# Vertical neighbour sum of a Laplacian: from one GpSimd add and one VectorE multiply-add to two VectorE multiply-adds, in seven of eight batches

## Chip, cores and metric

One core of a Trainium2 chip. The metric is the device time of one execution in microseconds; before the change it is 1092.33 us, the median of 3 runs (1091.39 to 1097.08).

## What is computed

A block with two residual steps over x of shape 8 x 512 x 512 (batch, row, column), in f32:

```python
x = x + attn(cond(x, weights[subject]))        # einsum per batch, then an RWKV attention
y = x                                          # 8 x 512 x 512
lap_x = left + right - 2 * y                   # neighbours in the last axis, reflected at the edges
lap_y = above + below - 2 * y                  # neighbours in the row axis, reflected at the edges
du = zX * lap_x + zY * lap_y + zR * y * (1 - y)   # zX, zY, zR: one number for each batch
x = x + moe(du)                                # router over 8 experts, capacity 512, two layers each
```

The change concerns lap_y alone: the term zY * (above + below).

## The kernel before, in words

**Layout.** A batch's 512 rows lie on 128 partitions, four rows to a partition (KT = 4). The tile x1h holds a batch's x after attention as six row blocks of 512 columns: blocks 1 to 4 are the partition's own rows, block 0 is the row above its first and block 5 the row below its last, copied from the neighbouring partitions by DMAs of SyncE (halo_above, halo_below, L417 to L423; semaphore s_halo). For row block r, the row is x1h[:, r + 1], the one above x1h[:, r] and the one below x1h[:, r + 2].

**Order of the work.** The program is written out by hand for every engine, in attention_bodies (L358): body(b) for b from 0 to 9, each engine with its own body function and its own fixed order, tied by semaphores. In body(b) TensorE makes batch b's projections V, K and R (project, L497), then the output product of batch b-1 (output_product, L519), then the gate projection of batch b, with the transposes and router logits of batch b-2 between its matmuls, then batch b's attention in four chunks, with the first product of batch b+1 between them. So three batches are under way at a time, and the Laplacian of batch b-2 is worked on beside the projections of batch b, for b from 2 to 7. Below, "the stage of batch b" is this part of body(b).

**How projections are fed.** Each projection has 4 tiles of 12 matmuls; tile t (0 to 15 over the four projections) needs three steps before it: ScalarE scales hs (h_scaled, L879), VectorE adds the shifted part (mixed_tile, L1175), ScalarE rounds the result to mix_hi (mix_high, L889), VectorE subtracts to get mix_lo (mixed_low, L1181), for which TensorE waits. mix_hi and mix_lo are rings of 4 tiles. VectorE also normalizes batch b-1's attention output (normalize, L1369 and L1374) and makes z_lo (L1362), whose fourth chunk output_product waits for (s_zlo). ScalarE makes the deviations (L1087, L1089); the K projection's second bank waits for the last of them (s_sd).

**The Laplacian.** VectorE's laplacian(b, n), L1191 to L1209, does one row block r = LAP_ORDER[n] of batch b: left plus right (L1200), the two edge columns (L1201), the product of ScalarE's linear factor (lap_factor, L947, semaphore s_lq) with y (L1203), plus zX times the horizontal sum (L1205), plus zY times the vertical sum into du (L1208). The vertical sum itself comes from GpSimd: vertical(b, n), L1574 to L1595, with two buffers in turn. It counts up s_lv, for which L1208 waits. In VectorE's body(b) the order is: mixed tiles 4 to 7 with low parts 4 and 5, z_lo 0, normalize, **laplacian 0**, low 6, low 7, tiles and low parts 8 and 9, z_lo 1, normalize, tiles 10 and 11, **laplacian 1**, low 10, low 11, z_lo 2, tiles 12 and 13, **laplacian 2**, z_lo 3, low 12, low 13, tiles 14 and 15, **laplacian 3**, low 14, low 15, then residual (L1237) for batch b-1. Tiles 0 to 3 are made at the end of body(b-1). In GpSimd's body(b) the four sums come first, released by the end of batch b-1's attention (the first two) and by VectorE's L1208 of two rows earlier (the others); then r_decay (L1606) and the scatters of batch b-2 (L1625).

**The last two batches.** Batch 6 has no stage of projections left: its laplacian calls stand between the chunks of batch 7's attention (L1490, one to a chunk, behind the chunk's masks L1328, k_decay L1334 and normalize), with tiles of their own (lh_alt in xw, lv_alt and lq_alt in hs, du_alt in xw). GpSimd adds for it behind the scatters of batch 5: sums 0 and 1 ahead of r_decay 3, sums 2 and 3 behind. Batch 7 (laplacian_row, laplacian_sum) has a form of its own with GpSimd sums, in another order of rows.

**SyncE.** Before it loads x of batch b-1 into x1h (L440), it waits for the Laplacian of batch b-2 to have finished with x1h: s_lap, s_lv, s_lq, and for its store.

Of the kernel before, what the change touches and what calls it, by code (L numbers as in the profile page):

```python
# [98 lines left out]
def build(nc, x, subj, zxyr, wcond, maa, wproj, wo, decay_heads, decay_rows, bonus, ln_wb, router_w,  # L99
# [3 lines left out]
    with ctx:  # L103
# [9 lines left out]
        def sem(name):  # L113
            return ctx.enter_context(nc.semaphore(name))
# [154 lines left out]
        s_wv = sem("s_wv")  # L269
        s_x1 = sem("s_x1")  # L270
        s_lap = sem("s_lap")
        NR = 32
        RT_BANK, RT_SHIFTED, RT_COUNT, RT_PREFIX = 1, 3, 8, 22
        s_rt = sem("s_rt")
# [103 lines left out]
        def _(sp):  # L378
# [50 lines left out]
            def body(b):  # L429
                if is_last(b - 1):  # L430
                    sp.wait_ge(s_proj, 16 * B)
                    for e in range(2):
                        load_weights(sp, Step(0, 0), e)
                if (b - 1).exists():

                    wait(sp, s_lap, (b - 2).at(20, 20))
                    wait(sp, s_lv, (b - 2).at(4, 4))
                    wait(sp, s_lq, (b - 2).at(4, 4))
                    wait(sp, s_store, (b - 2).at(16, 16))
                    sp.dma_start(x1h[:, 1:KT + 1, :],  # L440
                                 x[bass.ds((b - 1).index(), 1)].rearrange("a (p r) t -> (a p) r t", r=KT)
                                 ).then_inc(s_resid, 16)
                if b.exists() and (b + 1).exists():
                    load_xw(b + 1)
                if is_last(b - 1):
                    sp.wait_ge(s_x1, (b - 1).at(4, 1))
                    halo_above(b - 1)
                    sp.wait_ge(s_x1, (b - 1).at(4, 2))
                    sp.dma_start(x1h[P - 1:P, KT + 1, :], x1h[P - 1:P, KT - 1, :]).then_inc(s_halo, 16)
                    sp.wait_ge(s_x1, (b - 1).at(4, 3))  # L450
                    halo_below(b - 1)
                    sp.wait_ge(s_x1, (b - 1).at(4, 4))
                    store(b - 1)
                elif (b - 1).exists():
                    sp.wait_ge(s_x1, (b - 1).at(4, 4))
                    store(b - 1)
                    halo_above(b - 1)
                    halo_below(b - 1)
                    sp.dma_start(x1h[0:1, 0, :], x1h[0:1, 2, :]).then_inc(s_halo, 16)
                    sp.dma_start(x1h[P - 1:P, KT + 1, :], x1h[P - 1:P, KT - 1, :]).then_inc(s_halo, 16)  # L460
# [677 lines left out]
        def _(dve):  # L1138
# [52 lines left out]
            def laplacian(b, n):  # L1191
                r = LAP_ORDER[n]
                y = x1h[:, r + 1, :]
                s = b.index()
                lhr, lvr, lqr = lh_of(b)[:, n % 2, :], lv_of(b)[:, n % 2, :], lq_of(b)[:, n % 2, :]
                if n == 0:
                    after_attention(dve, b + 1)
                    if is_before_last(b):
                        dve.wait_ge(s_x1, b.at(4, 4))
                dve.tensor_tensor(lhr[:, 1:D - 1], y[:, 0:D - 2], y[:, 2:D], ALU.add).then_inc(s_lap, 1)  # L1200
                dve.tensor_scalar(lhr[:, 0:D:D - 1], y[:, 1:D - 1:D - 3], 2.0, None, ALU.mult).then_inc(s_lap, 1)  # L1201
                dve.wait_ge(s_lq, b.at(4, n + 1))
                dve.tensor_tensor(lqr, lqr, y, ALU.mult).then_inc(s_lap, 1)  # L1203
                dve.wait_ge(s_lap, b.at(20, 5 * n + 3))
                dve.scalar_tensor_tensor(lqr, lhr, zs[:, 0, bass.ds(s, 1)], lqr, ALU.mult, ALU.add).then_inc(s_lap, 1)  # L1205
                dve.wait_ge(s_lap, b.at(20, 5 * n + 4))
                dve.wait_ge(s_lv, b.at(4, n + 1))
                dve.scalar_tensor_tensor(du_of(b)[:, r, 0:D], lvr, zs[:, 1, bass.ds(s, 1)], lqr, ALU.mult,  # L1208
                                         ALU.add).then_inc(s_lap, 1)  # L1209

            def laplacian_row(b, n):
# [12 lines left out]
            def laplacian_sum(b, n):  # L1224

                r = LAST_SUMS[n]
                dve.wait_ge(s_lap, b.at(20, 16))
                dve.wait_ge(s_lv, b.at(4, n + 1))
                dve.scalar_tensor_tensor(du[:, r, 0:D], lv_of(b)[:, n, :], zs[:, 1, B - 1:B], du[:, r, 0:D], ALU.mult,
                                         ALU.add).then_inc(s_lap, 1)  # L1230

# [338 lines left out]
        def _(pool):  # L1570
# [2 lines left out]

            def vertical(b, n):  # L1574

                if is_last(b):
                    r = LAST_SUMS[n]
                    if n == 0:
                        pool.wait_ge(s_lap, 20 * (B - 1))
                        pool.wait_ge(s_x1, b.at(4, 3))  # L1580
                    elif n == 1:
                        pool.wait_ge(s_halo, b.at(96, 80))
                    elif n == 2:
                        pool.wait_ge(s_x1, b.at(4, 4))
                    else:
                        pool.wait_ge(s_edge, 1)
                else:
                    r = LAP_ORDER[n]
                    pool.wait_ge(s_halo, b.at(96, 96))
                    if n == 0:  # L1590
                        after_attention(pool, b + 1)
                    if n >= 2:
                        pool.wait_ge(s_lap, b.at(20, 5 * (n - 2) + 5))
                pool.tensor_tensor(lv_of(b)[:, n if is_last(b) else n % 2, :], x1h[:, r, :], x1h[:, r + 2, :],  # L1594
                                   ALU.add).then_inc(s_lv, 1)  # L1595

            def r_decay(b, c):

# [29 lines left out]
            def body(b):  # L1628
                now, before, last = b.exists(), (b - 1).exists(), (b - 2).exists()
                lap = last and now  # L1630
                if lap:
                    vertical(b - 2, 0)
                    vertical(b - 2, 1)
                if lap:
                    vertical(b - 2, 2)
                if lap:
                    vertical(b - 2, 3)
                if now and not before:
                    store_zeros()
                if is_last(b - 1):  # L1640
                    scatter(b - 2)
                    for n in range(KT):
                        vertical(b - 1, n)
                if is_last(b - 2):
                    scatter(b - 2)
                if not now:
                    return
                r_decay(b, 1)
                r_decay(b, 2)
                if lap:  # L1650
                    scatter(b - 2)
                if is_last(b):
                    vertical(b - 1, 0)
                    vertical(b - 1, 1)
                r_decay(b, 3)
                if is_last(b):
                    vertical(b - 1, 2)
                if is_last(b):
                    vertical(b - 1, 3)

            attention_bodies(body)

# [59 lines left out]
```

## Time and profile before

| what | value |
|---|---|
| median of 3 runs | 1092.33 us (1091.39 to 1097.08) |
| the profiled execution, its own time | 1093.02 us |
| its span | 1090.9 us, mean granted TensorE clock 0.957 |
| TensorE matmul busy | 973.0 us, 89% |
| VectorE busy | 721.6 us, 66% |
| ScalarE busy | 502.0 us, 46% |
| GpSimd busy | 186.9 us, 17% |
| chain that ended last | TensorE 64%, VectorE 14%, ScalarE 9%, issue 5%, DMA 4%, GpSimd 1% |

Times in the trace count from the start of the span. The profiled execution is one of its own; its time is 2.1 us above its span and 0.7 us above the median of the runs. A batch's body takes 99 to 100 us (windows of that length show the same instruction counts), the experts follow from about 877 us on. PE is TensorE, DVE VectorE, ACT ScalarE, POOL GpSimd, SP SyncE; L12 is line 12.

### The profile page before, as it was taken

To read this page: it belongs to the slowest core of one execution; us is meant where nothing else is said; L and a number is where in the kernel's file an instruction comes from. 1 tells how busy PE (TensorE), PEld (TensorE's weight loads), DVE (VectorE), ACT (ScalarE), POOL (GpSimd) and SP (SyncE) were. 2 spreads that over 40 slices of the span, in tenths; PEclk is the share of its full clock that TensorE was granted. 3 is DMA by queue.
4 is the path that set the end of the run, shared out by engine and by line. 5 is a ranking of instruction groups with operands and counts; after the bars stand their busy time and mean duration, and the time that the engine had idled before them with its cause. 6 is when DMAs were issued, how large, how long until landed. Compare 5 with 4: busy or idle time off the path is not lost.

```text
span 1090.9 us, 18290 instructions
## 1 busy us (share of the span) xinstructions
PE 973.0 (89%) x7232; PEld 732.9 (67%) x7232; DVE 721.6 (66%) x1413; ACT 502.0 (46%) x807; POOL 186.9 (17%) x134
## 2 busy tenths in 40 slices
PE   6889999989999999999999999999668389999992
PEld 2665786668667767766775677677446278888882
DVE  2775853793888489577938884894697645575641
ACT  3754742663375347337623743573361144444520
POOL 0003010110210031021101101210312203343522
PEclk9899999999999999999999999999787589999997
DMA  7018303002301410230032014102511274758643
GB/s 267 21 38 341 127 1 137 1 1 99 116 1 39 136 41 1 78 136 2 1 118 96 1 40 136 40 1 97 194 40 58 81 248 88 241 125 251 109 56 38
DMA packets 38978, 99.32 MB, mean 91 GB/s; under 512 B 5890, under 2 KB 6146, under 8 KB 34802
## 3 DMA queue, kind: packets, MB, share of 16 engines
q1 hardware_dynamic: 30034, 70.82, 18.8%
q0 software_dynamic: 8864, 27.40, 10.2%
q8 instruction: 55, 0.90, 0.3%
q14 instruction: 25, 0.20, 0.1%
HBM read 58.23 MB, written 35.78 MB: 86 GB/s over the span
## 4 chain that ended last, share of the span: by engine, by line
PE 64%; DVE 14%; ACT 9%; issue 5%; DMA 4%; POOL 1%; SPq 1%; ACTq 0%; DVEq 0%; POOLq 0%
PE bank L485 14%; PE bank L487 14%; PE bank L486 14%; PE bank L494 8%; DMA xw<-in_wcond 3%; PE bank L578 3%; PE bank L610 2%; PE bank L669 2%; PE bank L655 2%; DVE mixed_even L1175 2%; DVE mix_lo L1181 2%; ACT mix_hi L889 2%; ACT mixed_even L879 1%; PE bank L792 1%; DVE mixed_odd L1175 1%
## 5 line engine op out<-in xcount | busy, mean ns | idle before, releaser
L485 PE MATMUL bank<-mix_hi,p_hi 128*128 128x512 f32 x384 | 157.1, 409 | 20.8 <-ACT kr L928 11.6
L487 PE MATMUL bank<-mix_hi,p_lo 128*128 128x512 f32 x384 | 150.8, 393 | 0.0
L486 PE MATMUL bank<-mix_lo,p_hi 128*128 128x512 f32 x384 | 150.4, 392 | 0.0
L494 PE MATMUL bank<-xw 128*128 128x512 f32 x224 | 104.8, 605 | 4.5 <-DMA xw<-in_wcond 4.5
L485 PEld LDWEIGHTS bank<-mix_hi,p_hi 128*128 128x128 f32 x384 | 72.6, 189 | 43.0 <-issue 14.8
L1328 DVE TENSOR_TENSOR att<-bank,decay 128x512 f32<-128x512 f32 x128 | 81.3, 681 | 22.3 <-PE bank L610 18.0
L1670 POOL DMA_INDIRECT out_rows<-res,tok_i x32 | 68.7, 2145 | 141.9 <-DVE res L1545 134.6
L1594 POOL TENSOR_TENSOR att<-x1h 128x512 f32<-128x512 f32 x28 | 43.9, 1579 | 250.0 <-DVE du L1208 158.4
L487 PEld LDWEIGHTS bank<-mix_hi,p_lo 128*128 128x128 f32 x384 | 72.5, 189 | 15.9
L486 PEld LDWEIGHTS bank<-mix_lo,p_hi 128*128 128x128 f32 x384 | 72.6, 189 | 12.7
L1606 POOL TENSOR_TENSOR rdec<-kr,rpow 128x512 f32<-128x512 f32 x24 | 31.3, 1329 | 288.7 <-ACT zt L924 199.2
L494 PEld LDWEIGHTS bank<-xw 128*128 128x128 f32 x224 | 39.7, 189 | 51.3 <-issue 41.0
L1181 DVE TENSOR_TENSOR mix_lo<-mixed_odd,mix_hi 128x512 fp32r<-128x512 f32 x64 | 57.9, 905 | 14.9 <-ACT mix_hi L889 14.9
L889 ACT ACTIVATE mix_hi<-mixed_even 128x512 fp32r<-128x512 f32 x64 | 40.4, 631 | 52.9 <-DVE mixed_even L1175 26.4
L879 ACT ACTIVATE mixed_even<-hs,maa_not 128x512 f32<-128x512 f32 x64 | 46.0, 718 | 40.1 <-DVE mix_lo L1181 39.9
L1175 DVE SCALAR_TENSOR_TENSOR mixed_even<-hs,maa_sb,mixed_even 128x512 f32<-128x512 f32 x64 | 52.7, 824 | 15.3 <-ACT mixed_even L879 15.2
L964 ACT ACTIVATE rdec<-bank 128x512 f32<-128x512 f32 x28 | 16.6, 597 | 97.8 <-PE bank L550 97.8
L1263 DVE TENSOR_TENSOR lg<-bank,rb_sb 128x32 f32<-128x32 f32 x8 | 1.5, 192 | 89.6 <-PE bank L578 89.6
L485 PE MATMUL bank<-wo_hi,z_hi 128*128 128x512 f32 x128 | 52.2, 408 | 9.0 <-issue 9.0
L485 PE MATMUL bank<-p_hi,mix_hi 128*128 128x512 f32 x128 | 54.4, 425 | 5.7 <-DVE mix_lo L1181 5.7
L1374 DVE SCALAR_TENSOR_TENSOR zt<-yc,lnwb,zt 128x128 f32<-128x128 f32 x128 | 55.1, 493 | 0.0
L1175 DVE SCALAR_TENSOR_TENSOR mixed_odd<-hs,maa_sb,mixed_odd 128x512 f32<-128x512 f32 x64 | 53.9, 843 | 1.0
(182 smaller groups left out, 2196.4 us busy)
## 6 DMA issues: line engine op xcount, KB each, us to landing
w_raw<-in_w SPq DMA_DIRECT2D x16, 1024.0 KB, 10.7
slots<-du POOLq DMA_DIRECT2D x8, 1032.0 KB
rows_sb<-slots SPq DMA_DIRECT2D x8, 1032.0 KB, 4.8
xw<-in_x SPq DMA_DIRECT2D x32, 256.0 KB, 2.9
xw<-in_wcond SPq DMA_DIRECT2D x32, 256.0 KB, 3.6
x1h<-in_x SPq DMA_DIRECT2D x8, 1024.0 KB, 5.0
out_rows<-x1h SPq DMA_DIRECT2D x8, 1024.0 KB, 6.2
x1h<-x1h SPq DMA_DIRECT2D x16, 224.0 KB, 4.2
```

What stands on the lines that cost most here:

```text
L485: pe.matmul(dst, lhs_hi, rhs_hi, start=start, stop=False)
L486: pe.matmul(dst, lhs_hi, rhs_lo, start=False, stop=False)
L487: return pe.matmul(dst, lhs_lo, rhs_hi, start=False, stop=stop)
L494: last = pe.matmul(dst[:], xw[:, 0, r, m * P:(m + 1) * P], xw[:, 1, r, :], start=r == 0, stop=r == KT - 1)
L879: act.activation(mixed[t % 2][:], hs[:, tt, 1:T + 1], ACT.Copy, scale=maa_not[:, p, tt:tt + 1]).then_inc(s_scaled, 1)
L889: act.activation(mix_hi[:, t % RING, :], mixed[t % 2][:], ACT.Copy).then_inc(s_mhi, 1)
L1175: dve.scalar_tensor_tensor(m, hs[:, tt, 0:T], maa_sb[:, p, tt:tt + 1], m, ALU.mult, ALU.add).then_inc(s_mixed, 1)
L1181: dve.tensor_tensor(mix_lo[:, t % RING, :], mixed[t % 2][:], mix_hi[:, t % RING, :].bitcast(F32), ALU.subtract).then_inc(s_mix, 1)
L1328: dve.tensor_tensor(att[:, i, :], HIGH[i][:], decay[:, i, :, :].rearrange("p h q -> p (h q)"), ALU.mult).then_inc(s_mask, 1)
L1374: dve.scalar_tensor_tensor(z_chunk(zt, c)[:, g], yc[:, c % 2, g * P:(g + 1) * P].rearrange("p (q r) -> p r q", r=KT), lnwb[:, 1, g:g + 1], ...
L1594: pool.tensor_tensor(lv_of(b)[:, n if is_last(b) else n % 2, :], x1h[:, r, :], x1h[:, r + 2, :], ALU.add).then_inc(s_lv, 1)
L1670: pool.indirect_dma_start(out, bass.IndirectOffsetOnAxis(tok_i[:, e, r:r + 1], 0), res[:, e, r, :], None, compute_op=ALU.add).then_inc(s_a ...
```

## The change

In batches 0 to 6 GpSimd no longer adds the rows above and below. VectorE instead multiplies the row above by zY and adds it to the running sum, and then does the same with the row below, into du. The second of these waits for the first by a new semaphore, s_up_row. The wait on s_halo moves to VectorE (it was there already in batches 0 to 5). SyncE's wait on s_lv goes. The last batch keeps its GpSimd sums; its waits on s_lv count from zero, as no other batch counts it up.

```diff
@@ SyncE, body
                     wait(sp, s_lap, (b - 2).at(20, 20))
-                    wait(sp, s_lv, (b - 2).at(4, 4))
                     wait(sp, s_lq, (b - 2).at(4, 4))
@@ VectorE, laplacian
-                lhr, lvr, lqr = lh_of(b)[:, n % 2, :], lv_of(b)[:, n % 2, :], lq_of(b)[:, n % 2, :]
+                lhr, lqr = lh_of(b)[:, n % 2, :], lq_of(b)[:, n % 2, :]
                 if n == 0:
                     after_attention(dve, b + 1)
                     if is_before_last(b):
                         dve.wait_ge(s_x1, b.at(4, 4))
+                        dve.wait_ge(s_halo, b.at(96, 96))
...
                 dve.wait_ge(s_lap, b.at(20, 5 * n + 4))
-                dve.wait_ge(s_lv, b.at(4, n + 1))
-                dve.scalar_tensor_tensor(du_of(b)[:, r, 0:D], lvr, zs[:, 1, bass.ds(s, 1)], lqr, ALU.mult,
+                dve.scalar_tensor_tensor(lqr, x1h[:, r, :], zs[:, 1, bass.ds(s, 1)], lqr, ALU.mult,
+                                         ALU.add).then_inc(s_up_row, 1)
+                dve.wait_ge(s_up_row, b.at(4, n + 1))
+                dve.scalar_tensor_tensor(du_of(b)[:, r, 0:D], x1h[:, r + 2, :], zs[:, 1, bass.ds(s, 1)], lqr, ALU.mult,
                                          ALU.add).then_inc(s_lap, 1)
@@ VectorE, laplacian_sum (last batch)
-                dve.wait_ge(s_lv, b.at(4, n + 1))
+                dve.wait_ge(s_lv, n + 1)
@@ GpSimd, vertical: the branch for all batches but the last is gone
-                    r = LAP_ORDER[n]
-                    pool.wait_ge(s_halo, b.at(96, 96))
-                    if n == 0:
-                        after_attention(pool, b + 1)
-                    if n >= 2:
-                        pool.wait_ge(s_lap, b.at(20, 5 * (n - 2) + 5))
@@ GpSimd, body
-                if lap:
-                    vertical(b - 2, 0)
-                    vertical(b - 2, 1)
-                if lap:
-                    vertical(b - 2, 2)
-                if lap:
-                    vertical(b - 2, 3)
...
                 if lap:
                     scatter(b - 2)
-                if is_last(b):
-                    vertical(b - 1, 0)
-                    vertical(b - 1, 1)
                 r_decay(b, 3)
-                if is_last(b):
-                    vertical(b - 1, 2)
-                if is_last(b):
-                    vertical(b - 1, 3)
```

## Rows read from the trace of the kernel before

**Rows 1.** The page: engines' busy time; the group of GpSimd's sums into att.

```profile
PE 973.0 (89%) x7232; PEld 732.9 (67%) x7232; DVE 721.6 (66%) x1413; ACT 502.0 (46%) x807; POOL 186.9 (17%) x134
...
L1594 POOL TENSOR_TENSOR att<-x1h 128x512 f32<-128x512 f32 x28 | 43.9, 1579 | 250.0 <-DVE du L1208 158.4
```

**Rows 2.** Timeline of TensorE, batch 5's stage: start, duration (us), engine, line, operation, [idle].

```profile
516.23 0.50 PE L485 MATMUL bank<-mix_hi,p_hi 128*128 128x512 f32 x1 [1.53 <-ACT sq L1089]
...
521.12 0.49 PE L485 MATMUL bank<-mix_hi,p_hi 128*128 128x512 f32 x1
...
527.94 0.47 PE L485 MATMUL bank<-mix_hi,p_hi 128*128 128x512 f32 x1 [1.11 <-ACT kr L928]
...
539.01 0.39 PE L487 MATMUL bank<-mix_hi,p_lo 128*128 128x512 f32 x1
540.79 0.47 PE L485 MATMUL bank<-wo_hi,z_hi 128*128 128x512 f32 x1 [1.40 <-issue]
```

**Rows 3.** Timeline of VectorE in the same stage.

```profile
502.40 1.57 DVE L1175 SCALAR_TENSOR_TENSOR mixed_even<-hs,maa_sb,mixed_even 128x512 f32<-128x512 f32 x1 [0.32 <-ACT mixed_even L879]
503.90 1.78 DVE L1175 SCALAR_TENSOR_TENSOR mixed_odd<-hs,maa_sb,mixed_odd 128x512 f32<-128x512 f32 x1
...
518.92 0.75 DVE L1205 SCALAR_TENSOR_TENSOR att<-rdec,zs,att 128x512 f32<-128x512 f32 x1
519.71 0.75 DVE L1208 SCALAR_TENSOR_TENSOR du<-att,zs 128x512 f32<-128x512 f32 x1
520.38 0.68 DVE L1181 TENSOR_TENSOR mix_lo<-mixed_even,mix_hi 128x512 fp32r<-128x512 f32 x1
520.98 1.79 DVE L1181 TENSOR_TENSOR mix_lo<-mixed_odd,mix_hi 128x512 fp32r<-128x512 f32 x1
...
540.01 0.68 DVE L1362 TENSOR_TENSOR z_lo<-zt,z_hi 128x512 fp32r<-128x512 f32 x1
...
551.25 2.48 DVE L1237 TENSOR_TENSOR x1h<-bank,x1h 128x512 f32<-128x512 f32 x4 [3.70 <-DMA x1h<-in_x]
```

**Rows 4.** Timeline of GpSimd in the same stage.

```profile
502.13 2.99 POOL L1594 TENSOR_TENSOR att<-x1h 128x512 f32<-128x512 f32 x2 [14.55 <-PE bank L669]
520.60 1.61 POOL L1594 TENSOR_TENSOR att<-x1h 128x512 f32<-128x512 f32 x1 [15.48 <-DVE du L1208]
```

**Rows 5.** Timeline of VectorE in batch 1's stage, which has no Laplacian.

```profile
117.11 0.75 DVE L1175 SCALAR_TENSOR_TENSOR mixed_even<-hs,maa_sb,mixed_even 128x512 f32<-128x512 f32 x1 [0.32 <-ACT mixed_even L879]
```

**Rows 6.** Timeline of ScalarE in batch 5's stage.

```profile
505.77 0.63 ACT L889 ACTIVATE mix_hi<-mixed_odd 128x512 fp32r<-128x512 f32 x1 [1.07 <-DVE mixed_odd L1175]
...
515.54 0.63 ACT L1089 ACTIVATE sq<-sq 128x512 f32<-128x512 f32 x1
```

**Rows 7.** Timeline of VectorE in the attention of batch 7.

```profile
779.45 0.75 DVE L1205 SCALAR_TENSOR_TENSOR hs<-xw,zs,hs 128x512 f32<-128x512 f32 x1
785.49 1.67 DVE L1208 SCALAR_TENSOR_TENSOR xw<-hs,zs 128x512 f32<-128x512 f32 x1 [5.29 <-POOL hs L1594]
787.08 0.68 DVE L1328 TENSOR_TENSOR att<-bank,decay 128x512 f32<-128x512 f32 x1
...
792.66 2.43 DVE L1374 SCALAR_TENSOR_TENSOR zt<-yc,lnwb,zt 128x128 f32<-128x128 f32 x4
...
802.09 1.50 DVE L1374 SCALAR_TENSOR_TENSOR zt<-yc,lnwb,zt 128x128 f32<-128x128 f32 x4
```

**Rows 8.** Timelines of TensorE and of GpSimd in the attention of batch 7.

```profile
788.50 0.65 PE L632 MATMUL bank<-v_sb,kdec 128*32 128x32 f32 x32 [7.30 <-DVE kdec L1334]
...
784.11 2.48 POOL L1594 TENSOR_TENSOR hs<-x1h 128x512 f32<-128x512 f32 x2
```

**Rows 9.** Busy time, PEclk (granted clock), DMA share, GB/s of one window behind it.

```profile
812.00:829.30 17.30, 10.60 (x53) 10.13 (x52) 11.70 (x36) 6.09 (x12) 0.00 (x0) 0.64 0.18 62
```

**Rows 10.** The chain that ended last (start, us, what), in bodies 5 and 8.

```profile
558.62 0.79 PE bank L578 x8
...
817.27 1.84 PE bank L578 x8
```

More of the change, by code:

```diff
@@ L271, in build @@
         s_lap = sem("s_lap")
+        s_up_row = sem("s_up_row")
         NR = 32
@@ L1574, in vertical @@
             def vertical(b, n):
-                if is_last(b):
-                    r = LAST_SUMS[n]
-                    if n == 0:
[L1579 to L1586, printed above, removed]
-                else:
-                    r = LAP_ORDER[n]
-                    pool.wait_ge(s_halo, b.at(96, 96))
-                    if n == 0:
-                        after_attention(pool, b + 1)
-                    if n >= 2:
-                        pool.wait_ge(s_lap, b.at(20, 5 * (n - 2) + 5))
-                pool.tensor_tensor(lv_of(b)[:, n if is_last(b) else n % 2, :], x1h[:, r, :], x1h[:, r + 2, :],
-                                   ALU.add).then_inc(s_lv, 1)
+                r = LAST_SUMS[n]
+                if n == 0:
+                    pool.wait_ge(s_lap, 20 * (B - 1))
+                    pool.wait_ge(s_x1, b.at(4, 3))
+                elif n == 1:
+                    pool.wait_ge(s_halo, b.at(96, 80))
+                elif n == 2:
+                    pool.wait_ge(s_x1, b.at(4, 4))
+                else:
+                    pool.wait_ge(s_edge, 1)
+                pool.tensor_tensor(lv_of(b)[:, n, :], x1h[:, r, :], x1h[:, r + 2, :], ALU.add).then_inc(s_lv, 1)
             def r_decay(b, c):
@@ L1651, in body @@
                     scatter(b - 2)
-                if is_last(b):
-                    vertical(b - 1, 0)
-                    vertical(b - 1, 1)
                 r_decay(b, 3)
-                if is_last(b):
-                    vertical(b - 1, 2)
-                if is_last(b):
-                    vertical(b - 1, 3)
             attention_bodies(body)
```

## The prediction

> **What bounds the kernel now.** I read the page first: TensorE is busy for 973.0 of 1090.9 us, VectorE for 721.6, GpSimd for 186.9 [rows 1]. TensorE is the frame, so any gain is a gap in its matmuls that closes, and any loss a gap that opens. GpSimd's sums into att take 1.58 us each [rows 1]; 24 of those 28 belong to batches 0 to 5 and go, the last batch's four stay; batch 6's four (into hs) go too. How they stand to the other engines only the timelines show, so I went to these, engine by engine.
>
> First TensorE, in the stage where batch 5's projections run beside the Laplacian of batch 3 [rows 2]. A matmul follows the last by 0.23 us. The K projection starts its second group at 516.23, 1.53 us late, released by ScalarE's L1089. Its third tile starts at 521.12, just as VectorE's low part ends (520.38 + 0.68 = 521.06 [rows 3]). R begins at 527.94, 1.11 us of it a wait for ScalarE. R's last matmul starts at 539.01, and the output product, which could follow at 539.24, starts at 540.79. The view calls that wait "issue", but z_lo's last tile ends at 540.01 + 0.68 = 540.69 [rows 3], 0.10 us before. It does so, within 0.01 us, in all six such stages (batches 2 to 7). So the output product starts when VectorE gets there, and from 514 to 547 us VectorE has no gap. **VectorE bounds this stage**, though its mean share is 66%.
>
> Then VectorE's own rows [rows 3]. Four stand out: two L1175 of 1.57 and 1.78 us, and two L1181 of 1.79 us (one shown). The same L1175 takes 0.75 us in batch 1, which has no Laplacian beside it [rows 5], the plain L1181 takes 0.68 to 0.69. GpSimd's rows [rows 4] tell why: its sums run at 502.13 to 505.12 (two) and at 520.60 (one), exactly over the long instructions; the fourth, at 533.15, lies in the same way over the low part that starts at 533.52 and takes 1.79 us like the one shown. Each of the six stages has these four. An instruction of VectorE that reads two SBUF tensors stands still while GpSimd adds. The Trainium skill, SBUF — State Buffer, "SBUF: two separate sides", says the same: the port pair is an exclusive lock, and the loser blocks; the trace agrees, with 1.57 us for 0.75.
>
> **The change, part by part, batches 0 to 5.** Times are for the stage shown; minus is earlier.
> 1. Removed: the GpSimd sums. VectorE gets back 1.57 - 0.75 = 0.82 and 1.78 - 0.75 = 1.03, together 1.85 us, at tiles 2 and 3, and 1.79 - 0.69 = 1.10 us twice, at tiles 7 and 11 [rows 3, 5].
> 2. Added: one scalar_tensor_tensor a row, like L1205 in form (0.75 us). What counts is the pitch: L1205 at 518.92 to L1208 at 519.71 is 0.79 us, since the second waits for the first; L1208 to the next is 0.67 [rows 3]. The added one waits and is waited for: 0.79. Here a rule speaks otherwise. The Trainium skill, VectorE: DVE Perf Modes, "The DRAIN you can't avoid", says that a semaphore after each instruction costs nothing extra; by that the addition would be 0.67 and the gain summed below 2.4 us larger. The trace does not agree, 0.79 against 0.67, and the row decides.
> 3. Does the first 1.85 us travel? The next link is ScalarE: mix_hi at 505.77 waited 1.07 us for the long mixed_odd [rows 6]. From there to L1089's end at 515.54 + 0.63 = 516.17 it has one gap, of 0.27 us, for a VectorE row that itself waits on ScalarE. No other input is late: TensorE has used each ring slot, or finished V (514.0; the mix_hi that needs it would start at 514.2). So ScalarE's part shifts by 1.85, the K projection loses its wait of 1.53, and z_hi, on which VectorE's next block hangs, shifts too.
> 4. Along VectorE, each step from the last: at the first Laplacian -1.85; behind it +0.79 = -1.06 (low part 6: K's third tile starts 1.06 earlier, with a new wait of some 0.6 us); behind low part 7 -2.16; second Laplacian -1.37; low part 11 -2.47; third Laplacian -1.68. Then comes z_lo's last tile: **the output product starts 1.68 us earlier in each stage**. TensorE itself is through with R some 1.4 us earlier, since R's third tile waits for low part 10 (-1.37), so z_lo still decides.
> 5. The fourth Laplacian lies behind that: -0.89. It delays nothing: the gate projection's tiles are ready over 10 us ahead, and the load into x1h, issued after it, lands 0.89 earlier; residual, which waits 3.70 us for that load [rows 3], then ends ahead of the first transpose that needs it. Cover left: some 2 us; if it went, du's transposes in TensorE would wait. Costed at nothing. The dropped SP wait on s_lv costs nothing: it stands behind one on s_lap that came later.
> Six stages: 6 x 1.68 = 10.1 us.
>
> **Batch 6** sits in the last attention stage. VectorE's L1205 runs at 779.45 and L1208 only at 785.49, after 5.29 us of waiting for GpSimd, whose sum stood in its queue behind four scatters [rows 7, 8]; TensorE waits 7.30 us for kdec, at 788.50 [rows 8]. After: L1205, added one, L1208 at 779.45, 780.24, 781.03, next mask at 781.70 for 787.08: -5.38. The sum beside zt (four L1374 in 2.43 us for 1.50 [rows 7]) goes: -0.93. Two more Laplacians before the last masks add 0.79 each: -4.73. The fourth is hidden: it ends about 807.8, and z_lo behind it waits for ScalarE until 808.1. The new wait on s_halo finds rows that were copied in the stage before. So 4.7 us.
>
> POOL's queue: without the sums r_decay(3) stands directly behind the scatters, but waits for TensorE, as before; nothing gained. In the last batch the sums remain.
>
> **Sum.** 10.1 + 4.7 = 14.8 us. The profiled execution took 1093.02 us (span 1090.9 and 2.1 around it): 1078.2. Its time is 0.7 above the median, 1092.33: **1077.5**. Own range 1074 to 1081: 0.67 for 0.79 gives 2 to 3 us below; 0.5 us a stage lost in ScalarE gives 3 above.
>
> **Rivals.**
> A. *The clock*. In the last attention stage and behind it TensorE stands much and its granted clock is 0.64 in 812 to 829 [rows 9], a mixture of the 1.2 and 2.4 GHz levels. Eight L578 take 1.84 us there, 0.79 in a stage of full clock [rows 10]. With 5 us of standing gone the clock may stay up there: the stretch has four such groups, 4.2 us, hence 1073.3. Against: the stretch keeps its other waits, and the clock can fall elsewhere instead.
> B. *ScalarE holds the early gain*. If the 1.85 us is lost between tiles 3 and 6, say by the mix_hi that needs the whole of V, a stage changes by +0.79 x 3 - 2.20 = +0.17, six by +1.0; with batch 6's -4.7 it is 1088.6. Against: its single gap of 0.27 [rows 6].
> C. *Slower: VectorE is full*. If the long rows were not GpSimd's doing, z_lo's last tile comes 3 x 0.79 = 2.37 us later, six times 14.2; batch 6 still gives 5.38 - 1.58 = 3.8: +10.4, 1102.7. It decides from the point where less than 1.7 of a stage's 4.05 us (1.85 + 1.10 + 1.10) come back. For: VectorE has no gap in this stretch. Against: the four overlaps and batch 1's 0.75 [rows 4, 5]. The Trainium skill, Perfetto Trace Analysis, "Optimizing Scalar/DVE Operations", holds that work may well leave a saturated VectorE, even for GpSimd, though the shared port may spoil it; by its first half C is right, by its second the forecast.
> D. *No effect*, 1092: the sums would have to be off every path. Against: the 5.29 us.
>
> **How the numbers follow.** Forecast 0.77, A 0.12, B 0.07, C 0.03, D 0.01. About 0.5% (5.5 us) is what a measurement of this kernel can tell from no change. Faster: forecast and A, 0.89, and the part of B in which the early gain is lost only by half, 0.01: 0.90. Same: rest of B and D, 0.07. Slower: 0.03. The range takes the forecast's own, most of A below and half of the way to B above: 1071 to 1085.
>
> **What would show it.** Per stage four VectorE rows at 0.69 to 0.75 for 1.57 to 1.79, and four new ones at 0.75 us with a pitch of 0.79; K's wait for L1089 gone, a small one at its third tile; output product still 0.1 us behind z_lo's last tile, 37.2 us after V's start instead of 38.9; batch period 1.7 shorter; GpSimd 40 us less busy; kdec's wait of 7.3 us down to about 2. It would be wrong if long rows remain without GpSimd beside them, if the early shift is gone by the first Laplacian, or if the transfer into x1h comes to hold residual.

## Result and profile after

The change makes the kernel 1.2% faster: 1078.65 us (median of 4 runs, 1077.34 to 1081.74) against 1091.86 us for the kernel before (4 runs), a ratio of 0.9878 with a 95% interval of 0.9847 to 0.9909. The forecast was 1077.5. The profiled execution took 1077.34 us, its span is 1075.5 us (before 1090.9), so 15.4 us of span went.

The page of the kernel after: engines' busy time, and the shares of the chain that ended last.

```profile
PE 973.8 (91%) x7232; PEld 734.7 (68%) x7232; DVE 717.5 (67%) x1441; ACT 500.7 (47%) x807; POOL 144.8 (13%) x106
...
PE 63%; DVE 18%; ACT 8%; issue 4%; DMA 4%; SPq 1%; POOL 1%; ACTq 0%; DVEq 0%; POOLq 0%
```

TensorE does the same 973 us in a shorter span [rows 1]. VectorE has 28 instructions more and is nevertheless busy for 4 us less: that is the first sign that the sums cost more on VectorE, which they held up, than the second multiply-add does. GpSimd is busy for 42 us less.

Now the stage of batch 5, to be laid beside [rows 2]. V starts at 495.60 here and at 501.89 before. Timeline of TensorE, kernel after.

```profile
508.20 0.39 PE L485 MATMUL bank<-mix_hi,p_hi 128*128 128x512 f32 x1
...
513.75 0.50 PE L485 MATMUL bank<-mix_hi,p_hi 128*128 128x512 f32 x1 [0.60 <-DVE mix_lo L1181]
...
519.52 0.47 PE L485 MATMUL bank<-mix_hi,p_hi 128*128 128x512 f32 x1
...
526.04 0.50 PE L485 MATMUL bank<-mix_hi,p_hi 128*128 128x512 f32 x1 [0.80 <-DVE mix_lo L1181]
...
531.39 0.39 PE L487 MATMUL bank<-mix_hi,p_lo 128*128 128x512 f32 x1
532.86 0.47 PE L485 MATMUL bank<-wo_hi,z_hi 128*128 128x512 f32 x1 [1.08 <-issue]
```

The 1.53 us wait of K's second group is gone (508.20), and a smaller one of 0.60 us has come at its third tile (513.75). R starts (519.52) 23.92 us after V; before it was 26.05. The output product starts at 532.86, 37.26 us after V, for 38.90 before. Timeline of VectorE in the same stage, to be laid beside [rows 3].

```profile
496.12 0.75 DVE L1175 SCALAR_TENSOR_TENSOR mixed_even<-hs,maa_sb,mixed_even 128x512 f32<-128x512 f32 x1 [0.32 <-ACT mixed_even L879]
496.79 0.75 DVE L1175 SCALAR_TENSOR_TENSOR mixed_odd<-hs,maa_sb,mixed_odd 128x512 f32<-128x512 f32 x1
...
510.76 0.75 DVE L1206 SCALAR_TENSOR_TENSOR att<-rdec,zs,att 128x512 f32<-128x512 f32 x1
511.55 0.75 DVE L1208 SCALAR_TENSOR_TENSOR att<-x1h,zs,att 128x512 f32<-128x512 f32 x1
512.34 0.75 DVE L1211 SCALAR_TENSOR_TENSOR du<-x1h,zs,att 128x512 f32<-128x512 f32 x1
513.01 0.69 DVE L1181 TENSOR_TENSOR mix_lo<-mixed_even,mix_hi 128x512 fp32r<-128x512 f32 x1
513.61 0.69 DVE L1181 TENSOR_TENSOR mix_lo<-mixed_odd,mix_hi 128x512 fp32r<-128x512 f32 x1
...
532.07 0.69 DVE L1365 TENSOR_TENSOR z_lo<-zt,z_hi 128x512 fp32r<-128x512 f32 x1
...
544.17 2.48 DVE L1240 TENSOR_TENSOR x1h<-bank,x1h 128x512 f32<-128x512 f32 x4 [3.76 <-DMA x1h<-in_x]
```

The two tiles that took 1.57 and 1.78 us take 0.75 each, the low part that took 1.79 takes 0.69. The added multiply-add (L1208) costs its forecast pitch: 510.76, 511.55, 512.34 are 0.79 us apart. z_lo's last tile ends at 532.76, again 0.10 us before the output product, so VectorE still bounds the stage, and residual's wait for the load is what it was, 3.76 us for 3.70.

Counted from V's start, the shift of each step in this stage, forecast and measured:

| step | forecast | measured |
|---|---|---|
| VectorE, first Laplacian starts | -1.85 | -1.86 |
| low part 6 | -1.06 | -1.08 |
| second Laplacian starts | -2.16 | -2.13 |
| behind second Laplacian (low 10) | -1.37 | -1.33 |
| third Laplacian starts | -2.47 | -2.43 |
| z_lo's last tile ends | -1.68 | -1.65 |
| low part 14 | -0.89 | -0.85 |
| output product starts | -1.68 | -1.63 |

All six stages have the last value within 0.03 us. V to next V takes 97.3 us for 98.9 before.

The last attention, to be laid beside [rows 7, 8]. Timeline of VectorE, kernel after.

```profile
767.75 0.75 DVE L1206 SCALAR_TENSOR_TENSOR hs<-xw,zs,hs 128x512 f32<-128x512 f32 x1
768.53 0.75 DVE L1208 SCALAR_TENSOR_TENSOR hs<-x1h,zs,hs 128x512 f32<-128x512 f32 x1
769.32 0.75 DVE L1211 SCALAR_TENSOR_TENSOR xw<-x1h,zs,hs 128x512 f32<-128x512 f32 x1
769.99 0.68 DVE L1331 TENSOR_TENSOR att<-bank,decay 128x512 f32<-128x512 f32 x1
...
775.58 1.47 DVE L1377 SCALAR_TENSOR_TENSOR zt<-yc,lnwb,zt 128x128 f32<-128x128 f32 x4
```

Timeline of TensorE there, kernel after.

```profile
771.42 0.66 PE L632 MATMUL bank<-v_sb,kdec 128*32 128x32 f32 x32 [1.95 <-DVE kdec L1337]
```

The 5.29 us that VectorE waited for GpSimd are gone, the mask follows the row at once, normalize takes 1.47 us for 2.43, and TensorE waits 1.95 us for kdec where it waited 7.30.

**Where the 15.4 us of span are.** The six stages: 1.61 to 1.64 us each, 9.7 in all. The last attention (output product of batch 6 to that of batch 7): 89.71 before, 85.89 after, 3.8 us. The rest, 1.8 us, lies outside what was changed: V of batch 2 starts 1.0 us earlier (204.71 and 203.70); the batches from V to V take 98.92 us before, but two of them 99.34 and 99.93, and 97.30 after, one of them 97.72, another 1.0 us; and behind the last attention it is 0.2 us longer. These are differences of two single executions. The two named parts make 13.5 us, the medians of the runs differ by 13.2, and the forecast had 14.8. That the 15.4 us of span lie nearer to the forecast than the 13.5 do is chance.

### The profile page after: what moved, and what is told of

Its sections match the earlier page's. It is cut to its first block, busy times and chain, and to the rows that moved or that the text cites. A ratio compares the mean times of both kernels' runs of the same rounds, so it can differ in the third digit from the quotient of the medians.

```text
span 1075.5 us, 18234 instructions
## 1 busy us (share of the span) xinstructions
PE 973.8 (91%) x7232; PEld 734.7 (68%) x7232; DVE 717.5 (67%) x1441; ACT 500.7 (47%) x807; POOL 144.8 (13%) x106
## 4 chain that ended last, share of the span: by engine, by line
PE 63%; DVE 18%; ACT 8%; issue 4%; DMA 4%; SPq 1%; POOL 1%; ACTq 0%; DVEq 0%; POOLq 0%
PE bank L485 14%; PE bank L487 13%; PE bank L486 13%; PE bank L494 8%; PE bank L578 3%; DMA xw<-in_wcond 3%; PE bank L669 2%; PE bank L610 2%; ACT mix_hi L889 2%; DVE mixed_even L1175 2%; PE bank L655 2%; DVE zt L1377 2%; DVE mix_lo L1181 2%; ACT mixed_even L879 2%; PE bank L792 1%
## 5 line engine op out<-in xcount | busy, mean ns | idle before, releaser
L1175 DVE SCALAR_TENSOR_TENSOR mixed_even<-hs,maa_sb,mixed_even 128x512 f32<-128x512 f32 x64 | 47.9, 748 | 16.4 <-ACT mixed_even L879 16.3
L1181 DVE TENSOR_TENSOR mix_lo<-mixed_odd,mix_hi 128x512 fp32r<-128x512 f32 x64 | 44.7, 698 | 13.0 <-ACT mix_hi L889 13.0
L1372 DVE SCALAR_TENSOR_TENSOR yc<-yc,lnwb,sq 128x128 f32<-128x128 f32 x128 | 44.7, 411 | 12.8 <-ACT sq L1089 12.8
L487 PE MATMUL bank<-wo_hi,z_lo 128*128 128x512 f32 x128 | 51.4, 402 | 0.0
L486 PE MATMUL bank<-wo_lo,z_hi 128*128 128x512 f32 x128 | 51.2, 400 | 0.0
```

The source lines that it names most:

```text
L486: pe.matmul(dst, lhs_hi, rhs_lo, start=False, stop=False)
L487: return pe.matmul(dst, lhs_lo, rhs_hi, start=False, stop=stop)
L1175: dve.scalar_tensor_tensor(m, hs[:, tt, 0:T], maa_sb[:, p, tt:tt + 1], m, ALU.mult, ALU.add).then_inc(s_mixed, 1)
L1181: dve.tensor_tensor(mix_lo[:, t % RING, :], mixed[t % 2][:], mix_hi[:, t % RING, :].bitcast(F32), ALU.subtract).then_inc(s_mix, 1)
L1372: dve.scalar_tensor_tensor(y, y, lnwb[:, 0, g:g + 1], sq[:, c % 2, g * P:(g + 1) * P], ALU.mult, ALU.mult).then_inc(s_nrm, 1)
```

## Experiments

Two kinds of theory were to be told apart. **The lock** (the forecast's): a VectorE instruction with two SBUF inputs stands still while GpSimd adds, and what comes back is handed down VectorE's order to z_lo and so to TensorE. **The wait**: what helps is only that VectorE no longer waits for s_lv, or that GpSimd's queue is emptier. Batch 6 has a visible wait for GpSimd, 5.29 us; the theories differ on the six stages. Line numbers in the rows are those of each kernel. Each ratio is to the kernel before, timed on the same occasion (medians 1090.9 to 1093.15 us). The cuts of code leave out the counts of the semaphores that each variant had to adapt.

### The two halves alone

e_steady_only is the kernel after, with batch 6's sums back on GpSimd. e_b6_only is the opposite: batch 6 as after, batches 0 to 5 as before.

```diff
@@ e_steady_only, VectorE, laplacian (GpSimd's part, the sums of batch 6 as before, left out)
+                if is_before_last(b):
+                    dve.wait_ge(s_lv, n + 1)
+                    dve.scalar_tensor_tensor(du_of(b)[:, r, 0:D], lv_of(b)[:, n % 2, :], ..., lqr, ALU.mult, ALU.add)
+                    return
@@ e_b6_only, VectorE, laplacian (GpSimd's part, the sums of batches 0 to 5 as before, left out)
+                if not is_before_last(b):
+                    dve.wait_ge(s_lv, b.at(4, n + 1))
+                    dve.scalar_tensor_tensor(du_of(b)[:, r, 0:D], lv_of(b)[:, n % 2, :], ..., lqr, ALU.mult, ALU.add)
+                    return
```

Expected of e_steady_only:

> The change in batches 0 to 5 alone; batch 6 keeps its GpSimd sums. Theory P (GpSimd's sum holds up two-input instructions of VectorE; giving it up returns 4.05 us a stage for 2.37 of added work): six stages at 1.65 us earlier each, 9.9 us off the kernel before, about 1082; output product 37.2 us after V's start in every stage, as in the changed kernel; VectorE's wait of 5.3 us for GpSimd in the last attention is back. Rival W (only VectorE's waits for GpSimd's results cost time, and the trace shows a long one in batch 6 alone): no change from before, about 1092.

Measured: 1083.95 us, ratio 0.9924 (0.99 to 0.9948); output product 37.24 us after V, last attention 89.72 us.

Expected of e_b6_only:

> The change in batch 6 alone; batches 0 to 5 keep their GpSimd sums. P: stages as before (output product 38.9 us after V's start), last attention 3.8 us shorter: about 1088. W: the whole gain, about 1079.

Measured: 1087.58 us, ratio 0.996 (0.9936 to 0.9983); output product 38.88 us after V, last attention 85.89 us.

The halves are independent, and they add up: by their ratios 0.8% and 0.4%, together the whole's 1.2%. Each leaves the other's place as it was to 0.02 us. In the stages of e_b6_only SyncE no longer waits for s_lv, as in the kernel after, and they take what they took before: that wait cost nothing. Two thirds of the gain and more are the six stages, in which VectorE's rows show no wait for a sum.

### The sums put back beside the new arithmetic

e_ghost4 keeps the two multiply-adds and lets GpSimd add the four rows again in batches 0 to 5, into tiles that nobody reads; VectorE's last step of a row waits for that sum, as before. So it does extra work, and the output does not depend on it. e_fill4 puts a fill of the same tile in the sum's place (a write, no read), e_copy4 a copy of one row (one read, one write).

```diff
@@ VectorE, laplacian
                 dve.wait_ge(s_up_row, b.at(4, n + 1))
+                if not is_before_last(b) and n in (0, 1, 2, 3):
+                    dve.wait_ge(s_lv, b.at(4, n + 1))
@@ GpSimd, body
+                if lap:
+                    for n in (0, 1, 2, 3):
+                        vertical(b - 2, n)
@@ GpSimd, vertical, batches 0 to 5 (waits as before): one of the three
+                    pool.tensor_tensor(lv_of(b)[:, n % 2, :], x1h[:, r, :], x1h[:, r + 2, :], ALU.add)   # e_ghost4
+                    pool.memset(lv_of(b)[:, n % 2, :], 0.0)                                              # e_fill4
+                    pool.tensor_copy(lv_of(b)[:, n % 2, :], x1h[:, r, :])                                # e_copy4
```

Expected of e_ghost4:

> The changed kernel, with GpSimd's four sums of batches 0 to 5 put back at their old places, their results used by nobody (VectorE's last multiply-add still waits for them, so that the buffer stays safe). P: the four long rows of VectorE are back (1.57, 1.78, 1.79, 1.79 us for 0.69 to 0.75), each stage 4.05 us longer than in the changed kernel, 2.4 longer than before: six times 4.05 is 24.3, about 1103, which is also the rival of the prediction in which VectorE is full. W: nobody waits long for them, so about 1079 to 1080.

Measured: 1107.81 us, ratio 1.0135 (1.01 to 1.0169). The output product starts 41.23 us after V, 3.99 more than after, where the forecast's terms add up to 4.05. Timeline of VectorE, e_ghost4, batch 5:

```profile
511.10 1.58 DVE L1175 SCALAR_TENSOR_TENSOR mixed_even<-hs,maa_sb,mixed_even 128x512 f32<-128x512 f32 x1 [0.32 <-ACT mixed_even L879]
512.60 1.77 DVE L1175 SCALAR_TENSOR_TENSOR mixed_odd<-hs,maa_sb,mixed_odd 128x512 f32<-128x512 f32 x1
```

Timeline of GpSimd, e_ghost4:

```profile
510.83 3.00 POOL L1602 TENSOR_TENSOR att<-x1h 128x512 f32<-128x512 f32 x2 [14.60 <-PE bank L669]
```

The long tiles are back, under the two sums, in a kernel that uses none of them. That excludes the new arithmetic as the source of the gain. The kernel is nevertheless 4.8 us slower than expected. In the profiled execution 4.5 us are these: in three of the six stages (batches 3, 5 and 6) the output product took 12.58, 12.58 and 12.48 us for 11.04. Timeline of TensorE in batch 3's stage, and busy time, granted clock (third from last) of the 5 us around it, e_ghost4:

```profile
347.70 0.71 PE L485 MATMUL bank<-wo_hi,z_hi 128*128 128x512 f32 x1 [2.18 <-issue]
```

```profile
346.00:351.00 5.00, 3.30 (x8) 2.66 (x9) 4.78 (x10) 2.50 (x5) 0.00 (x0) 0.68 0.00 0
```

TensorE had stood for 2.18 us; then eight matmuls come at a pitch of 0.43 us for 0.23, and the clock granted over the 5 us is 0.68, a mixture of the two levels. A longer wait here brought its own surcharge, in some stages and not in others.

Expected of e_fill4:

> As the run with the four sums put back, but GpSimd fills the same buffer with zeros (a memset, which reads nothing) in place of each sum. P as the lock of the Trainium skill's page SBUF - State Buffer states it for two-input instructions (only against a GpSimd instruction that reads SBUF): no long rows, about 1079. If any GpSimd instruction that writes 128x512 holds VectorE up: long rows, up to 1103 less what a memset is shorter than a sum. W: about 1079.

Measured: 1080.6 us, ratio 0.9866 (0.9827 to 0.9905), output product 37.24 us after V, as in the kernel after. Timelines of GpSimd, and then of VectorE, e_fill4:

```profile
497.57 0.99 POOL L1602 MEMSET att<- 128x512 f32 x2 [14.57 <-PE bank L669]
```

```profile
497.87 0.75 DVE L1175 SCALAR_TENSOR_TENSOR mixed_even<-hs,maa_sb,mixed_even 128x512 f32<-128x512 f32 x1 [0.33 <-ACT mixed_even L879]
```

Expected of e_copy4:

> As the runs with four sums and with four fills put back, but GpSimd copies the row above (reads one SBUF tensor, writes one). If a read of SBUF is what holds VectorE's two-input instructions up: VectorE rows beside the copies are long, by about as long as a copy takes beyond what they hide, and the stage is longer than 37.2 us. If only a GpSimd instruction with two inputs does it: 37.2 us, about 1079. The fill (writes only, half a microsecond each) left the stage at 37.2.

Measured: 1086.77 us, ratio 0.9957 (0.9936 to 0.9978), output product 38.50 us after V (+1.26). Timelines of GpSimd, and then of VectorE, e_copy4:

```profile
501.81 1.64 POOL L1602 COPY att<-x1h 128x512 f32<-128x512 f32 x2 [14.31 <-PE bank L669]
```

```profile
502.09 0.88 DVE L1175 SCALAR_TENSOR_TENSOR mixed_even<-hs,maa_sb,mixed_even 128x512 f32<-128x512 f32 x1 [0.32 <-ACT mixed_even L879]
502.89 1.09 DVE L1175 SCALAR_TENSOR_TENSOR mixed_odd<-hs,maa_sb,mixed_odd 128x512 f32<-128x512 f32 x1
```

Three instructions in the same place: the copy lengthens both tiles, the sum doubles both, the fill neither. As the fill carries the same semaphores and waits as the sum, the wait on s_lv and the fuller queue cost nothing in these stages: **the wait theory falls** for batches 0 to 5, that is for 9.7 us of the gain. What costs is that GpSimd reads SBUF beside a VectorE instruction that reads two SBUF tensors, and the shorter the read, the less it costs (four copies 1.26 us a stage, four sums 3.99).

The ends of the rows show how the hold-up works. The sum at 520.60 ends at 522.21, and the low part beside it at 520.98 + 1.79 = 522.77 [rows 3, 4], 0.56 us later. The second copy and the second fill of each pair, on GpSimd in e_copy4 and then in e_fill4:

```profile
502.37 1.08 POOL L1602 COPY att<-x1h 128x512 f32<-128x512 f32 x1
```

```profile
498.04 0.52 POOL L1602 MEMSET att<- 128x512 f32 x1
```

The copy ends at 503.45, the tile beside it at 502.89 + 1.09 = 503.98. In before, e_b6_only, e_ghost4, e_copy4, e_ghost01 and e_ghost23 there are 120 such long instructions in the stages, and every one ends 0.54 to 0.56 us after the GpSimd instruction that it met, be it a sum or a copy. So VectorE does stand still until GpSimd is through, and then needs its last 0.55 us; what it loses is set by when GpSimd ends. GpSimd stands still in its turn: this second copy, which began during the first tile, takes 1.08 us where the first took 0.61, and a sum takes 1.61 us here where one that met no such instruction takes 1.27 (e_steady_only, below).

VectorE's rows alone would not clear the fill: a fill is over so soon (0.52 us) that this rule would lengthen a tile by at most 0.04 us. Its own row clears it. The second fill runs in the middle of the first tile, as the second copy does, and takes 0.52 us like all 24 fills. The two go side by side.

### Which of the four sums costs what

e_ghost01 puts only sums 0 and 1 back, e_ghost23 only 2 and 3.

```diff
-                if not is_before_last(b) and n in (0, 1, 2, 3):
+                if not is_before_last(b) and n in (0, 1):    # e_ghost23: (2, 3)
...
-                    for n in (0, 1, 2, 3):
+                    for n in (0, 1):                         # e_ghost23: (2, 3)
```

Expected of e_ghost01:

> The changed kernel with GpSimd's sums 0 and 1 alone put back in batches 0 to 5 (they run beside mixed tiles 2 and 3). Tests step 3 of the prediction: the early 1.85 us travels through ScalarE's chain to the output product. If it does: each stage 1.85 us longer than in the changed kernel, six times 11.1, about 1090, and K's wait for the deviation of about 1.5 us is back. If ScalarE or TensorE swallows it (rival B): at most 2 us in all, about 1080.

Measured: 1087.74 us, ratio 0.9958 (0.9937 to 0.9979), output product 39.11 us after V (+1.87). Timeline of TensorE, e_ghost01:

```profile
518.16 0.50 PE L485 MATMUL bank<-mix_hi,p_hi 128*128 128x512 f32 x1 [1.53 <-ACT sq L1089]
```

Expected of e_ghost23:

> The changed kernel with GpSimd's sums 2 and 3 alone put back (beside low parts 7 and 11). If all of it reaches the output product: 2.20 us a stage, 13.2 in all, about 1092. If low part 7's delay is swallowed before low part 10: 1.10 us a stage, 6.6 in all, about 1085.

Measured: 1093.52 us, ratio 1.0006 (0.9985 to 1.0026), output product 39.39 us after V (+2.15); two of its stages have the same fall of the clock.

1.87 and 2.15 are the forecast's 1.85 and 2.20. The first pair shows that step 3 held: what is lost at tiles 2 and 3, 14 us ahead of the first Laplacian and with ScalarE between, arrives undiminished at z_lo. It brings K's wait of 1.53 us back too, and that wait costs nothing beyond it. Between them the two runs put back 4.02 us a stage, e_ghost4 3.99.

### The order on VectorE

If z_lo bounds the stage, moving Laplacian rows behind what TensorE waits for should gain further. e_order2 moves only the third Laplacian behind z_lo 3. e_order012 also moves the first behind low 7 and the second behind low 11. e_order_before makes these three moves in the kernel before. The cut shows the move of e_order2.

```diff
-                if lap:
-                    laplacian(b - 2, 2)
                 if before:
                     z_low(b - 1, 3)
+                if lap:
+                    laplacian(b - 2, 2)
```

Expected of e_order2:

> The changed kernel with Laplacian 2 alone moved behind z_lo's last tile. z_lo is then ready some 3.8 us sooner, and TensorE's wait of 1.2 us ahead of the output product goes: 7 us in all, about 1071.5. If the load of x1h or the residual takes its place: about 1078.

Measured: 1071.1 us, ratio 0.9795 (0.9767 to 0.9823), output product 36.01 us after V.

Expected of e_order012:

> The changed kernel with VectorE's order altered in batches 0 to 5: Laplacian 0 behind low part 7 (was ahead of 6), Laplacian 1 behind low part 11 (was ahead of 10), Laplacian 2 behind z_lo's last tile (was ahead of it). If VectorE's place in the order, not its load, sets the output product: TensorE's waits at K's third tile (0.9), R's third tile (1.2) and the output product (1.2) go, up to 3.3 us a stage; the residual, which waits for the load of x1h behind Laplacian 3, then comes within 1 us of the transposes that need it, so 2.3 us a stage, 14 in all, about 1065. Rival: VectorE's load sets it (its work up to Laplacian 3 stays the same), the residual comes too late for the transposes and TensorE waits there instead: 1078 or no more than 3 us less.

Measured: 1067.2 us, ratio 0.9769 (0.9739 to 0.9799), output product 34.65 us after V; z_lo ends at 33.47, over 1 us ahead. TensorE bounds the first part of the stage now. The gate projection, though, takes 17.1 us for 16.2. Timelines of VectorE and then of TensorE, e_order012:

```profile
540.93 2.49 DVE L1240 TENSOR_TENSOR x1h<-bank,x1h 128x512 f32<-128x512 f32 x4 [3.71 <-DMA x1h<-in_x]
```

```profile
541.77 0.63 PE L550 MATMUL bank<-cst,du 128*128 128x128 f32 x4 [0.69 <-DVE x1h L1240]
```

This is the cover of step 5: du's transposes now wait for residual. The prediction named it as what would come next, and here it has come, worth 0.9 us a stage.

Expected of e_order_before:

> The kernel before, with the same three Laplacians moved, GpSimd's sums kept. P: tiles 2 and 3 are still stretched by 1.85 us, K's wait for the deviation stays (1.5), the other two sums fall on other two-input instructions; output product about 36.4 us after V's start (38.9 before, 34.65 with change and order); about 1079, so the change is worth some 12 us with this order as well. Rival: once VectorE's order is right, its load no longer matters and the change is worth nothing or costs: 1067 or below.

Measured: 1079.18 us, ratio 0.9858 (0.9831 to 0.9885), output product 36.73 us after V. With the long tiles 2 and 3 still there, K waits. Timeline of TensorE, e_order_before:

```profile
508.46 0.50 PE L485 MATMUL bank<-mix_hi,p_hi 128*128 128x512 f32 x1 [1.52 <-ACT sq L1089]
```

The change is worth its while under either order, but somewhat less under the new one. The medians say 13.2 us under the old order and 12.0 under the new (1079.18 to 1067.2), the ratios to the kernel before 13 and 10. In the profiled executions the six stages and the last attention give 13.5 us under the old order and 10.4 under the new (7.0 and 3.4): the stages up to the output product are 2.09 us shorter, but 0.9 us of that goes again in the wait for residual, which e_order_before does not have. The runs do not tell 12 from 10.

### The wait inside a row

The forecast priced the added instruction at 0.79 us, not 0.67, since it waits for the instruction right ahead of it. e_chain reorders a row so that one such pair less is left: product, horizontal sum, edges, row above, horizontal term, row below. e_order_chain is that with the three moves.

```diff
-                dve.tensor_tensor(lhr[:, 1:D - 1], y[:, 0:D - 2], y[:, 2:D], ALU.add).then_inc(s_lap, 1)
-                dve.tensor_scalar(lhr[:, 0:D:D - 1], y[:, 1:D - 1:D - 3], 2.0, None, ALU.mult).then_inc(s_lap, 1)
                 dve.wait_ge(s_lq, b.at(4, n + 1))
                 dve.tensor_tensor(lqr, lqr, y, ALU.mult).then_inc(s_lap, 1)
+                dve.tensor_tensor(lhr[:, 1:D - 1], y[:, 0:D - 2], y[:, 2:D], ALU.add).then_inc(s_lap, 1)
+                dve.tensor_scalar(lhr[:, 0:D:D - 1], y[:, 1:D - 1:D - 3], 2.0, None, ALU.mult).then_inc(s_lap, 1)
...
```

Expected of e_chain:

> The changed kernel with each row's steps in another order (product with y, horizontal sum, edges, row above, horizontal term, row below), so that one dependent pitch of 0.79 us becomes a plain one. If waiting for the instruction just before costs 0.12 us (0.79 against 0.67), a row gets 0.1 us shorter, three rows 0.3 to 0.4 us a stage, 2 us in all: about 1076.5. If the wait is free and 0.79 belongs to the operation, no change: 1078.7.

Measured: 1074.91 us, ratio 0.9822 (0.9794 to 0.985), output product 36.87 us after V, 0.37 earlier than after. Timeline of VectorE, e_chain:

```profile
510.34 0.77 DVE L1206 SCALAR_TENSOR_TENSOR att<-x1h,zs,att 128x512 f32<-128x512 f32 x1
511.14 0.75 DVE L1210 SCALAR_TENSOR_TENSOR att<-rdec,zs,att 128x512 f32<-128x512 f32 x1
511.93 0.75 DVE L1212 SCALAR_TENSOR_TENSOR du<-x1h,zs,att 128x512 f32<-128x512 f32 x1
512.60 0.68 DVE L1181 TENSOR_TENSOR mix_lo<-mixed_even,mix_hi 128x512 fp32r<-128x512 f32 x1
```

The pair that is gone is the product and the term behind it: in the kernel after the next instruction starts 0.72 us behind the product, here 0.60. Three Laplacians lie ahead of the output product, and 0.37 / 3 is the same 0.12 us, as is 0.79 - 0.67. Six stages make 2.2 us. The medians differ by 3.7 us and the ratios by 0.0056, some 6 us, so what the whole is worth is known less well. In the profiled execution another 1.75 us are in the last attention (84.14 us for 85.89). Of these 0.31 come ahead of the last masks (61.77 us after batch 6's output product for 62.08), where three shorter rows lie; the rest comes behind, where the clock also fell in other places, and was not separated.

Expected of e_order_chain:

> Both: the three Laplacians moved behind the tiles that TensorE waits for, and the row's steps in the other order. The stage up to the output product is TensorE's already (34.65 us), but residual still comes too late for the transposes in the gate projection (that takes 17.1 us for 16.2); four rows end 0.4 to 0.5 us sooner, so 0.4 us a stage comes back: 1067.2 less 2.5, about 1064.7. If the gate projection is held by something other than residual: 1067.

Measured: **1062.49 us**, ratio 0.9715 (0.9683 to 0.9747), the fastest of all. The output product starts 34.52 us after V, hardly earlier than in e_order012, but the gate projection ends 0.6 us earlier, since residual comes earlier.

## Why the prediction was right, step by step

- **What bounds the stage** (z_lo's last tile): held, with the same 0.10 us between the two in all stages; e_order2 and e_order012 show it from the other side. The prediction saw no gap in VectorE from 514 us on; there are small ones, 0.43 us at 514 and 0.13 and 0.16 us between the first Laplacian and z_lo's last tile (0.19 and 0.10 after). They take little from the step.
- **Step 1, the long rows are GpSimd's doing**: held, +3.99 us with the sums put back for 4.05. The runs made it narrower: reading is what does it. They also bear out the words "stands still", by the 0.55 us that every held-up instruction needs behind GpSimd's end. The Trainium skill, SBUF — State Buffer, "SBUF: two separate sides", has the condition in the same form, that a VectorE instruction with two SBUF inputs takes the shared pair only against a GpSimd one that reads SBUF; the copy's 1.08 us on GpSimd where the fill keeps its 0.52, and the tiles' 1.09 us beside that copy, agree.
- **Step 2, 0.79 us for the added instruction**: held, by the rows and by e_chain. The Trainium skill, VectorE: DVE Perf Modes, "The DRAIN you can't avoid", has it from a chain of copies that a semaphore after each costs nothing extra, and the prediction set its 0.79 us against that. The rows do not contradict it: the instructions with 0.79 us to the next and those with 0.67 all raise a semaphore when done. What differs is whether the next one waits for it, and taking one such wait out of each row gave 0.37 us a stage.
- **Step 3, the early gain travels through ScalarE**: held (-1.86 at the first Laplacian; e_ghost01). Rival B falls with it.
- **Step 4**: held to 0.06 us a stage. 9.7 us for 10.1 is that 0.06, six times.
- **Step 5, the fourth Laplacian hidden**: held; residual's wait was unchanged, and the cover ended only when the stage was shortened by another 2.6 us.
- **Batch 6**: the mechanism held, the term was mis-sized: 3.8 us for 4.73. Up to the last masks the forecast is exact: from the output product of batch 6 they started 66.75 us before and 62.08 after, 4.67 less. Behind them 0.85 us went again, and the granted clock tells where. Busy time and granted clock of that stretch of TensorE's work, kernel before and then after:

```profile
807.00:809.70 2.70, 2.04 (x32) 1.21 (x32) 2.70 (x7) 2.70 (x2) 0.00 (x0) 1.00 0.00 0
```

```profile
790.60:794.10 3.50, 3.22 (x32) 1.82 (x32) 3.46 (x8) 0.93 (x1) 0.00 (x0) 0.57 0.02 5
```

  The same 32 matmuls took 2.58 us before, at clock 1.00, and 3.29 us after, at 0.57. The forecast had the clock as a rival only in the direction of a gain (A), and treated "it can fall elsewhere instead" as an objection to it, where it was a cost to be put into the range. The other profiled executions bear this out. Eleven have the new batch 6: in nine of them these matmuls are slow (3.10 to 3.29 us), with a last attention of 84.14 to 85.89 us. The two others are e_ghost01 and e_order2. In e_ghost01, whose batch 6 is that of the kernel after, the clock fell earlier, around 799 us, where it kept nothing up: the last masks start 62.03 us after the output product, as in the kernel after (62.08). There the 32 matmuls take 2.58 us and the last attention 85.00, which is 4.71 less than before, for 4.73. The three executions with the old batch 6 have 2.58 us each. Busy time and granted clock of the same stretch, e_ghost01:

```profile
804.50:807.20 2.70, 2.08 (x32) 1.21 (x32) 2.70 (x6) 2.31 (x2) 0.00 (x0) 1.00 0.00 0
```

- **Rival A** (four groups at full clock, 4.2 us): fell. The chain that ended last, kernel after, still has them slow:

```profile
801.72 1.85 PE bank L578 x8
```

- **Rival C** (VectorE full, slower): its condition is real, its fact was not. VectorE is full, and a further instruction does cost 0.79 us; but 4.05 us a stage came back, well over the 1.7 from which it decides. e_ghost4 is this rival made true: the added instructions without the relief, 1107.81 us.
- **Rival D**: excluded by both halves.

## What to carry to other kernels

Work that leaves a busy VectorE for GpSimd is paid for twice where VectorE reads two SBUF tensors at that time: lay the two engines' timelines over each other and count how much longer the same instruction takes than in a stage without GpSimd, before the instruction count decides. Then follow what comes back along the engine's own order to the tile that TensorE waits for, to its name and not to "issue"; the terms so found held to 0.06 us a stage, and the one that missed by more, batch 6's, missed by what a fall of the clock cost. The same reading told what was left: putting the rows behind the tiles that are waited for, and no instruction right behind the one it waits for, brought some 16 us more.

## What the hardware showed beyond the forecast

- The hold-up needs a GpSimd read, and it goes both ways: VectorE's instruction ends 0.55 us after GpSimd's, and GpSimd's takes longer in its turn. A fill goes beside VectorE freely. And it needs two SBUF inputs on VectorE: in e_steady_only a sum of GpSimd runs beside VectorE instructions that read one PSUM bank and one SBUF tensor, and none of them is long. Timelines of GpSimd and then of VectorE, e_steady_only:

```profile
786.26 1.27 POOL L1605 TENSOR_TENSOR hs<-x1h 128x512 f32<-128x512 f32 x1 [4.21 <-DVE xw L1210]
```

```profile
786.03 0.68 DVE L1336 TENSOR_TENSOR att<-bank,decay 128x512 f32<-128x512 f32 x1
786.63 0.68 DVE L1342 TENSOR_TENSOR kdec<-bank,kpow 128x512 f32<-128x512 f32 x1
```

- In a stage where TensorE otherwise never rests, one wait of 2.2 us was followed by some eight matmuls at a pitch of 0.43 for 0.23 us, in three of six stages of e_ghost4 and two of e_ghost23. It was in none of the 48 stages of the eight kernels whose wait at this place is 0.9 to 1.5 us (after: 1.08). So a wait that grew by 1.1 us cost 1.1 us in some stages and 2.6 in others. What decides between stages with the same wait stays open.
